# One attention step in another order on VectorE, GpSimd, TensorE and ScalarE, with a ring of six softmax weight chunks

### What does this kernel compute?

```python
# x: (16, 256, 128), 16 heads of D = 8, 16 sequences of 256 tokens; weights as inputs
def attn(x):
    spike = sigmoid(x @ Wimp.T + bimp) > threshold
    alpha = sigmoid(x @ Walpha.T + balpha)                 # per token and head
    q, k, v = split(x @ Wqkv.T + bqkv)
    euclid = q @ k.T / sqrt(D)
    qh, kh = expmap0(scale * unit(q)), expmap0(scale * unit(k))
    m = maximum(qh[0] * kh[0] - qh[1:] @ kh[1:].T, 1 + 1e-6)
    hyper = -arccosh(m) ** 2 / softplus(log_k)
    scores = where(causal, (1 - alpha) * euclid + alpha * hyper, -inf)
    return (softmax(scores) * spike) @ v @ Wout.T + bout
def ffn(x):                                                # one of 8 experts per token
    e = argmax(x @ Wr.T)
    y = gelu(x @ W1[e] + b1[e]) @ Wo + bo + x
    return normalised(y) * gamma + beta
x = x + layernorm(attn(layernorm(x)))
x = x + layernorm(ffn(layernorm(x)))
```

### Which lines change?

On VectorE the six floors come first in a step, with the squares of the chunks 0 and 1 between them; squares and maxima are separate functions, and the squares of a chunk come ahead of the maxima of an earlier one. GpSimd's operand work is cut in vectors, upper (the rounded high parts) and lower (the rests); upper waits for the squares of chunk 0, lower for those of chunk 1, the last lower piece for the first sum of roots, and vectors runs a step earlier, after the last squares. The softmax weights have six buffers in place of four, the two new ones in space that is free at that time. On TensorE attention on chunk 2 moves into the next step, and the order of products, transposes and attention follows; ScalarE takes the last maxima among its square roots, and each chunk of roots waits for the transposes of the same chunk two steps back.

```diff
--- before.py
+++ after.py
+        PD = 6
+
+        def weights_of(b, k):
+
+            u = k % PD
+            if u < 4:
+                return pt[:, u, :].rearrange("p (n q) -> p n q", q=P)
+            home = yatt[:, NT - 8:NT, :] if b < NB - 5 else hs[:, 0:8, :]
+            return home[:, (u - 4) * 4:(u - 3) * 4, :]
+
         def items(prev, work):
             if prev and work:
-                return [("floor", 0), ("floor", 1), ("mix", 0), ("floor", 2), ("floor", 3), ("mix", 1), ("floor", 4),
-                        ("floor", 5), ("mix", 2), ("mix", 3), ("mix", 4), ("mix", 5)]
+                return [("floor", c) for c in range(NC_)] + [("mix", c) for c in range(NC_)]
...
@@ -475,50 +484,53 @@
...
+            def vectors(b):
...
+            def upper(b):
+
+                pool.wait_ge(tok_step, b * TS + 6)
+                reuse(pool, opd_ok, b * 32)
+                for n in range(4):
+                    high, low, given = operand(n)
+                    nc.gpsimd.tensor_scalar(high, given, 1.0, 0.0, ALU.mult, ALU.add).then_inc(tok_step, 1)
+                pool.wait_ge(tok_step, b * TS + 10)
+
+            def lower(b, first, end):
+
+                for n in range(first, end):
+                    high, low, given = operand(n)
+                    last = nc.gpsimd.tensor_tensor(low, given, high, ALU.subtract)
+                    last.then_inc(tok_ok if n == 3 else tok_step, 1)
+                if end == 4:
+                    pool.wait_ge(tok_step, b * TS + 13)
+                    pool.wait_ge(tok_ok, b + 1)
 
             def factors(b, par, first):
                 if not first:
...
             def step(s, par, has_prev=True, has_two=True, work=True, build=True):
-                if has_prev and not has_two:
-                    pool.wait_ge(fac_ok, 2)
+
+                b, bpar = s - 1, 1 - par
                 if work:
                     factors(s, par, not has_prev)
-                if build and has_prev:
-                    tokens(s + 1)
-                for c in range(NC_):
-                    if has_prev:
-                        split_max(s - 1, 1 - par, c)
-                    if work and c in (2, 3):
-                        add_roots(s, par, ZV + c - 2)
-                    if work and c == 3:
-                        values(s, par, not has_prev)
-
-            tokens(0)
-            tokens(1)
+                if not has_prev:
+                    add_roots(s, par, 4)
+                    add_roots(s, par, 5)
+                    values(s, par, True)
+                    pool.wait_ge(fac_ok, 2)
+                    vectors(s + 2)
+                    return
+                if build:
+                    pool.wait_ge(x_ok, b * NC_ + 1)
+                    upper(s + 1)
+                    pool.wait_ge(x_ok, b * NC_ + 2)
+                    lower(s + 1, 0, 3)
+                split_max(b, bpar, 0)
+                if build:
+                    pool.wait_ge(z_ok, s * ZV + 1)
+                    lower(s + 1, 3, 4)
+                split_max(b, bpar, 1)
+                if work:
+                    add_roots(s, par, 4)
+                split_max(b, bpar, 2)
+                if work:
+                    add_roots(s, par, 5)
+                split_max(b, bpar, 3)
+                if work:
+                    pool.wait_ge(z_ok, (s + 1) * ZV)
+                    values(s, par, False)
+                split_max(b, bpar, 4)
+                if s + 2 < NB:
+                    pool.wait_ge(x_ok, (b + 1) * NC_)
+                    vectors(s + 2)
+                split_max(b, bpar, 5)
+
+            for b in range(2):
+                vectors(b)
+                upper(b)
+                lower(b, 0, 4)
             steps(pool, step)
 
 
@@ -814,7 +850,7 @@
...
-                                pt[:, k % 4, n * P:(n + 1) * P], start=(k == 0 and n == 0),
+                                weights_of(b, k)[:, n, :], start=(k == 0 and n == 0),
                                 stop=(k == HALVES - 1 and g == quads[-1] and t == tt))
...
@@ -861,38 +897,50 @@
...
                 if has_prev and work:
                     prod(2)
                     prod(3)
+                    if has_two:
+                        turn(a, par, 5)
+                        attend(a, par, 2)
                     prod(4)
                     prod(5)
+                    if has_two:
+                        attend(a, par, 3)
                     prod(6)
-                    if has_two:
-                        turn(a, par, 5)
                     prod(7)
                     if has_two:
-                        attend(a, par, 3)
-                    for pos in range(8, 10):
-                        prod(pos)
+                        attend(a, par, 4)
+                    prod(8)
                     turn_max(b, bpar, 0)
-                    if has_two:
-                        attend(a, par, 4)
-                    prod(10)
+                    prod(9)
+                    turn(b, bpar, 0)
                     turn_max(b, bpar, 1)
-                    turn(b, bpar, 0)
                     if has_two:
                         attend(a, par, 5)
-                    prod(11)
+                    prod(10)
                     turn(b, bpar, 1)
-                    turn_max(b, bpar, 2)
                     if has_two:
                         untangle(a)
+                    turn_max(b, bpar, 2)
                     attend(b, bpar, 0)
+                    turn(b, bpar, 2)
+                    prod(11)
+                    turn_max(b, bpar, 3)
+                    attend(b, bpar, 1)
+                    turn(b, bpar, 3)
+                    produce(s + 1, 1 - par, build, True, 0, free=(s, users[-2]))
+                    turn_max(b, bpar, 4)
+                    turn(b, bpar, 4)
+                    produce(s + 1, 1 - par, build, True, 1, free=(s, users[-1]))
+                    turn_max(b, bpar, 5)
+                    return
                 elif work:
                     for pos in range(2, NC_):
...
@@ -932,21 +980,8 @@
                     pe.wait_ge(ao_ok, 6)
                     untangle(b)
                     return
-                if has_prev:
-                    turn(b, bpar, 2)
-                    attend(b, bpar, 1)
-                    turn_max(b, bpar, 3)
-                if work:
-                    produce(s + 1, 1 - par, build, True, 0, free=(s, users[-2]))
-                if has_prev:
-                    turn(b, bpar, 3)
-                    turn_max(b, bpar, 4)
-                if work:
-                    produce(s + 1, 1 - par, build, True, 1, free=(s, users[-1]))
-                if has_prev:
-                    attend(b, bpar, 2)
-                    turn(b, bpar, 4)
-                    turn_max(b, bpar, 5)
+                produce(s + 1, 1 - par, build, True, 0, free=(s, users[-2]))
+                produce(s + 1, 1 - par, build, True, 1, free=(s, users[-1]))
 
...
@@ -1121,8 +1156,9 @@
...
-                    reuse(act, pv_ok, b * HALVES + k - 3)
-                    nc.scalar.activation(pt[:, k % 4, :], tra[j][:, :], ACT.Exp).then_inc(exp_ok, 1)
+                    reuse(act, pv_ok, b * HALVES + k - PD + 1)
+                    nc.scalar.activation(weights_of(b, k), tra[j][:, :].rearrange("p (n q) -> p n q", q=P),
+                                         ACT.Exp).then_inc(exp_ok, 1)
 
             def evac_max(b, c):
...
-                        if has_two and c in (0, 5):
-
-                            act.wait_ge(t_ps, (s - 2) * HALVES + (10 if c == 0 else 12))
+                        if has_two:
+                            act.wait_ge(t_ps, (s - 2) * HALVES + 2 * c + 2)
                         act.wait_ge(w_ok, s * NC_ + c + 1)
                         nc.scalar.activation(za[:, par, c, :], zb[:, c, :], ACT.Sqrt,
                                              scale=0.5 / (HS * HS)).then_inc(s1_ok, 1)
                         act.wait_ge(s1_ok, s * NC_ + c + 1)
                         nc.scalar.activation(zb[:, c, :], zb[:, c, :], ACT.Sqrt, bias=1.0,
                                              scale=0.5 / (HS * HS)).then_inc(s_ok, 1)
...
+                if has_prev:
+                    evac_max(s - 1, 0)
                 if has_two:
                     exps(s - 2, 5)
-                if has_prev:
-                    evac_max(s - 1, 0)
                 for c in range(NC_):
-                    if work:
-                        log(s, par, c)
-                    if has_prev and c < 5:
+                    log(s, par, c)
+                    if has_two and c == 1:
+                        feature_y(s - 2)
+                    if has_prev and c < 4:
                         evac_max(s - 1, c + 1)
                     if has_prev and c < 5:
                         exps(s - 1, c)
-                    if has_two and c == 0:
-                        feature_y(s - 2)
 
             lengths_root(1)
@@ -1424,7 +1461,7 @@
```

(80 more changed lines are left out.)

### What did one profiled run look like?

How to read it: one execution, slowest core, us unless ns; L and a number is a source line. 1 busy time by engine, 2 the same in 40 slices (tenths; PEclk the granted TensorE clock), 3 DMA queues, 4 the chain that set the end, 5 groups by cost and what they waited for, 6 DMA issues and landing times.

```text
span 993.1 us, 16477 instructions
## 1 busy us (share of the span) xinstructions
PE 652.4 (66%) x5210; PEld 518.4 (52%) x5210; DVE 779.4 (78%) x2356; ACT 591.4 (60%) x868; POOL 563.5 (57%) x969
## 2 busy tenths in 40 slices
PE   2540257887877877977887877879935404866750
PEld 1320035765755755756755756758834304866750
DVE  5798899999999999999999999997657401656661
ACT  3541887787687787787697687785352101443441
POOL 3340366766766667667657667534243277677653
PEclk9885568988988988979978989989975555978885
DMA  8130021121112111112112112104000026344400
GB/s 264 55 68 18 0 35 30 23 43 22 23 28 38 23 30 36 22 22 44 22 23 44 23 22 43 22 2 111 1 1 1 28 107 244 102 134 134 126 19 12
DMA packets 88069, 50.78 MB, mean 51 GB/s; under 512 B 69403, under 2 KB 82078, under 8 KB 87984
## 3 DMA queue, kind: packets, MB, share of 16 engines
q1 hardware_dynamic: 81968, 32.82, 15.0%
q0 software_dynamic: 6016, 16.92, 5.1%
HBM read 21.12 MB, written 12.35 MB: 34 GB/s over the span
## 4 chain that ended last, share of the span: by engine, by line
DVE 40%; PE 23%; issue 12%; POOL 10%; ACT 10%; DMA 2%; DVEq 1%; SPq 0%; POOLq 0%; ACTq 0%
DVE za L1434 12%; PE yps L815 8%; DVE za L1441 7%; DVE zb L1412 5%; PE tra L793 4%; DVE za L1448 4%; POOL rows_d L634 3%; ACT za L1152 3%; POOL out_x L648 3%; PE tra L788 2%; ACT zb L1155 2%; POOL zb L654 2%; PE score L714 1%; ACT pt L1125 1%; POOL var L654 1%
## 5 line engine op out<-in xcount | busy, mean ns | idle before, releaser
L1434 DVE SCALAR_TENSOR_TENSOR za<-za,acb 128x256 f32<-128x256 f32 (+1 forms) x512 | 209.9, 474 | 2.9 <-ACT za L1118 2.9
L815 PE MATMUL yps<-pt,vone 128*72 128x128 f32 x1536 | 195.9, 283 | 0.0
L815 PEld LDWEIGHTS yps<-pt,vone 128*72 128x72 f32 x1536 | 178.3, 149 | 6.0 <-issue 3.2
L734 PE MATMUL score<-opd 32*128 32x128 f16 (+1 forms) x1024 | 86.6, 272 | 143.2 <-DVE mxs L1441 85.2
L1441 DVE CUSTOM_DVE_ANT_0 za<-score,za 128x256 f32<-128x256 f32 (+1 forms) x512 | 150.1, 353 | 21.8 <-DVE za L1434 20.1
L553 POOL CAST mterm<-mxs 128x4 bf16<-128x4 f32 (+1 forms) x96 | 49.2, 513 | 167.4 <-DVE mxs L1441 158.2
L793 PE MATMUL tra<-ident,za 128*128 128x128 f32 x768 | 135.8, 307 | 0.0
L734 PEld LDWEIGHTS score<-opd 32*128 32x128 f16 x1024 | 31.5, 97 | 196.2 <-DVE mxs L1441 98.1
L1125 ACT ACTIVATE pt<-tra 128x512 f32<-128x512 f32 x192 | 106.1, 595 | 19.3 <-PE tra L793 17.0
L1412 DVE TENSOR_SCALAR zb<-score 128x1024 f32<-128x1024 f32 x96 | 113.2, 1217 | 5.1 <-PE score L734 5.1
L793 PEld LDWEIGHTS tra<-ident,za 128*128 128x128 f32 x768 | 104.0, 161 | 3.0
(11 more groups left out here) (213 smaller groups left out, 1252.2 us busy)
## 6 DMA issues: line engine op xcount, KB each, us to landing
rows_d<-za SPq DMA_DIRECT2D x1, 5280.0 KB, 21.3
za<-rows_d SPq DMA_DIRECT2D x10, 528.0 KB, 3.9
za<-in_w,zb POOLq DMA_INDIRECT x40, 3.9
out_x<-zb,za POOLq DMA_INDIRECT x40, 2.3
xin<-in_x SPq DMA_DIRECT2D x1, 512.0 KB, 4.7
opd<-stk SPq DMA_TRANSPOSE x32, 4.3
rows_d<-big,zb POOLq DMA_INDIRECT x32, 2.4
big<-in_wo SPq DMA_DIRECT2D x1, 256.0 KB
```

Of the source, the lines that this page charges most:

```text
L734: last = nc.tensor.matmul(bank2[:, col:col + width], opd[32 * r:32 * r + 32, par, kind, 0, tt, g, :], opd[32 * r:32 * r + 32, par, kind, 1 ...
L815: last = nc.tensor.matmul(yps[0:YW, col:col + P], vflat[:, par, t, first:first + YW], pt[:, k % 4, n * P:(n + 1) * P], start=(k == 0 and n ...
L1434: last = V.scalar_tensor_tensor(v, v, acb[:, par, tt * H + h:tt * H + h + 1], v, ALU.mult, ALU.mult)
```

### What were the times without the change?

| | |
|---|---|
| median of 3 runs | 996.2 us (994.93 to 997.45) |
| the profiled execution's own time | 994.85 us |
| its span in the profile | 993.1 us |
| busy PE / DVE / ACT / POOL | 652.4 / 779.4 / 591.4 / 563.5 us |
| granted TensorE clock, mean | 0.816 |
| floor, line 1412 (DVE) | x96, mean 1217 ns |
| square, line 1434 (DVE) | x512, mean 474 ns |
| maximum, line 1441 (DVE) | x512, mean 353 ns; 21.8 us idle before it, 20.1 us of that after line 1434 |
| sum of roots, line 1448 (DVE) | x64, mean 1525 ns |

### Faster or slower?

Change in run time: +2.3%.

The changed kernel takes 1018.1 us (1017.53 to 1022.91) against 995.6 us of the kernel before on the same chip: ratio 1.0234, interval 1.0199 to 1.0269. It is slower by some 23 us.

A forecast was written before the change was run, and what follows sets the result against it. VectorE, about 95% busy, was taken to bound the attention steps. Gains of 3.3 and 1.2 us, less 1.3 us for late banks, give 3.2 us times 14 full steps, 45 us: 951 us, between 930 and 984.

The forecast's parts named there:

- TensorE's new order makes each bank come late: Attention steps: late score banks turn VectorE's gain into waits, step 40.5 us, about 1013 us; chance of slower 0.08.
- 1.3 us a step for late banks: Attention steps: VectorE will wait for score banks, as attention on the third chunk comes a step later; 1.3 us given back.
- TensorE's 32 us of work: TensorE, the nearest rival to VectorE as bound: 82% busy at granted clock 0.91, some 32 us of a step.
- The contention of GpSimd's operand work with VectorE's squares, 3.3 us a step: First chunk's squares on VectorE: gating GpSimd's rounding and subtraction behind the first two squares gives back 3.3 us a step.
- 5.47 us from a single step: VectorE's square pass of the first chunk, under GpSimd's operand work, takes 5.47 us; the second chunk's takes 2.18 us.
- GpSimd's sums and splits still collide with squares, as now: Attention steps: collisions of GpSimd's sums and splits with VectorE's squares stay as before the change; no size given.
- The 0.21 us between squares and maxima, six times: VectorE, between each chunk's squares and maxima: a wait of 0.21 us goes, six times a step, 1.2 us.

### Why was the prediction wrong?

The prediction was 951 us, 45 us faster; measured were 1018.1 us, 23 us slower (ratio 1.0234, 1.0199 to 1.0269).

**The main cause, missed.** ScalarE's copy of the last chunk's maxima moved behind a table load and two square roots of the next step (1.28, 1.06 and 1.06 us). TensorE, which takes its instructions in the program's order, waits for it with the transposes of that chunk, 3.52 us in each step, and the new order puts the product of VectorE's fifth floor behind those transposes and behind attention on chunk 2. With the idle stretch the granted clock also falls to 0.50, so that attention takes 3.19 us in place of 1.97. From the start of the wait to the end of that product 9.6 us pass, against 3.5 us without the late copy: 3.5 us more by the wait, 2.5 us by the clock. VectorE's last two floors start 2.3 to 3.7 us late, 3.0 us on average; from 150 to 650 us its floors waited 49.1 us, before 5.1 us. With that copy alone put ahead of the roots the kernel took 976.3 us, 42 us less. With attention on chunk 2 alone put ahead of the transposes, into the hole, it took 978.3 us, and with both 974.9 us: one hole, two ways to close it. The late copy alone in the kernel before costs nothing (990.6 us against 995.9), since its TensorE order has the products ahead of the transposes. It takes the two parts together to make the loss.

**"TensorE's new order makes each bank come late."** The prediction named this as the strongest way to a slower end, at 40.5 us a step and 1013 us, and gave it a chance of 0.08. That is the side on which the time fell, though not by every bank: VectorE waited before two of six floors, 0.5 to 1.5 us before the second and 2.3 to 3.7 us before the fifth. The step grew by 1.7 us, from 37.43 to 39.15, where this rival reckoned with 1.2 us on top of 39.3. In its forecast the prediction gave back 1.3 us a step for late banks, and this is the step that turned a gain into a loss: the floors' waits grew by 3.6 us a step (39.7 us in the 10.2 steps from 200 to 600 us, against 3.5 us in 10.7). It compared TensorE's 32 us of work with the step, and work was not what failed: with the early copy TensorE has the same instructions and the step is 36.2 us. What had to be followed was one wait along the program order of two engines. The diff showed it: the copy behind a pair of roots, and the transposes that need it ahead of the fifth floor's product. ScalarE's other new waits, of the roots for transposes two steps back, show no cost: its roots waited for floors alone, 8.8 us from 150 to 650 us.

**The contention of GpSimd's operand work with VectorE's squares, 3.3 us a step.** The mechanism was right, the size wrong. Both inputs of the squares lie in SBUF; beside GpSimd's work a pass of 2.18 us took 3.27 to 6.86 us, while floors and maxima, which read PSUM, kept 1.22 and 0.29 us. The Trainium skill, page "SBUF — State Buffer", section "Who interferes with whom", states the rule: a VectorE instruction with two SBUF inputs contends with a GpSimd instruction that reads SBUF. The traces agree. The gates are also needed in the new order: with the copy put first and the gates taken out the kernel took 1039.6 us, 63 us more than with them. But the prediction took its 5.47 us from a single step of 39.3 us. That step was odd: its second floor had waited 1.04 us for its product, so that the squares began only 0.45 us ahead of GpSimd's rounding, where 1.9 us is usual. Rounding and subtractions both fell on the first pass, and the second took only 2.18 us. Eleven of 13 steps last 37.0 to 37.6 us; the two passes together take 6.5 us in a usual one (3.27 and 3.25), 6.6 us on average, and 4.4 us in the changed kernel, so some 2.1 us a step were to be had. With the gates alone the kernel before fell to 975.4 us, 20 us less, not 46.

**The collisions that moved.** "GpSimd's sums and splits still collide with squares, as now" was wrong, and the prediction's sum had nothing for it. In the new order the squares of the large chunks run beside GpSimd's last operand piece and its sums of roots: over 200 to 600 us they cost 95.8 us for 160, 9.6 us a step of 16, against 72.2 us for 172, 6.7 us, before. That is 2.9 us a step lost. In the kernel before, the large squares ran at 1.66 to 1.73 us; what GpSimd's sums lengthened there were VectorE's third and fourth sums of roots, to 1.84 us and more from 1.21. In the new order those sums take 1.22 us each against 1.54 us on average, four a step, which gives 1.3 us back. The first squares gained 2.1 us (46.5 us for 168, against 69.0 us).

**The 0.21 us between squares and maxima, six times.** Right: 13.1 us of waits in 10.7 steps went, 1.2 us a step.

**The sum, redone.** Won: 2.1 (first squares), 1.3 (sums of roots), 0.75 (waits ahead of the maxima, net of a new one of 0.56 us a step that goes with the late product). Lost: 2.9 (large squares), 3.6 (floors). That makes 2.35 us a step more, where 1.7 us is measured; the records of neighbouring instructions overlap by some 0.08 us, so busy times count a little double. With the copy put first the whole reordering takes 36.2 us a step, no better than the gates alone: the large squares still cost 2.4 us a step more than before, and the floors wait 1.6 us. What the squares put apart from the maxima had won went to the moved collisions and to the waits of floors 0 and 1. That last balance is read from the traces; no run undid the moved collisions by themselves, and so it is not shown how near to 951 us the order could come without them.

### What carries over to other kernels?

When work is reordered on in-order engines, follow every wait that was moved to the instruction that it now holds back: a copy of 0.27 us, late by 3.4 us, cost 42 us because the next engine's most urgent product stood behind its consumer. The total work of TensorE, 32 us in a step of 39, did not show it. Read the size of an effect from several steps, or from the group's mean over a stretch, since one step out of the timeline may be the odd one (5.47 us where 3.27 us was usual). And when a collision is gated away, ask what the gated work, and the work that now follows closer, will meet next.

### What did the runs show of the hardware?

- The price of the contention went by when GpSimd's operand work began against the squares: the same eight instructions took 2.18 us alone, 3.27 us where the rounding began 1.9 us behind their start, 5.47 us where it began 0.45 us behind, and 6.86 us where it began 0.7 us ahead and the four subtractions followed at once. It goes both ways: GpSimd's difference of 128x8 elements, 0.20 us when alone, took 1.46 us (from 334.00 in the changed kernel) beside a VectorE sum of roots of 1.21 us (from 334.19), whose inputs lie both in SBUF.
- With TensorE idle for 3.52 us the granted clock went from 1.00 to 0.50, and the work after it (some 5.5 us) ran at 0.50 to 0.57. With the wait down to 1.62 us the granted clock behind it stayed at 1.00 and the transposes kept their short times.
